# A graph network on one core: the no-edge penalty made on GpSimd in the second layer instead of on ScalarE in the first

## The chip, the cores and the metric

The kernel runs on one core of a Trainium2 chip. The metric is the device time of one launch in microseconds. A core has five engines with instruction streams of their own: TensorE (PE in the profile, its weight loads PEld), VectorE (DVE), ScalarE (ACT), GpSimd (POOL) and SyncE (SP, which here only starts DMA transfers). They wait for each other by semaphores.

## The reference

There are 6250 nodes with 128 features and 206250 edges. Four graph networks follow one another; after each, its result is added to the nodes' rows and a layer norm is taken.

```python
x = layernorm(x + L0(x, ..., src, dst, edge_type))   # two relational layers
x = layernorm(x + L1(x, src, dst))                   # x + sum of neighbours, to the source
x = layernorm(x + L2(x, edges, ...))                 # attention over the edges
x = layernorm(x + L3(x, edge_attr, src, dst))        # sum of x[src] + attributes, to the destination
```

In L2 an edge has the score e = leaky(s_from[src] + s_to[dst]), and the softmax over the edges of one destination first takes the greatest score:

```python
seg_max = segment_max(e, dst);  e_exp = exp(e - seg_max[dst])
alpha = e_exp / segment_sum(e_exp, dst)[dst]
```

## The kernel before

Nodes are cut into 49 tiles of 128. The kernel turns the edges into dense tables of counts: for each tile of 128 nodes a 128 x 6272 table in fp16, by source and by destination. The later networks are matrix products with these tables. To find the greatest score in L2, a penalty of 1e34 in bf16 is laid against each pair of nodes without an edge, so there is a third table, `no_edge_penalty` (`k.pen_d`): 0 where a count is at least one, and 1e34 where it is 0. Each table has 49 x 128 x 6272 elements in device memory.

The stages run one after the other, with a barrier between them: `phase_prepare`; `phase_first` (the first relational layer, which also makes the tables); `phase_second` (the second relational layer); the sum to the source; the attention; the edge sum. Programs named `wide` serve inputs with too many edges in a place and are not run here.

**The first layer** (`phase_first`, names with f_) runs 49 tiles. GpSimd gathers 35 rows of 128 a tile by indirect DMA (L643); the gathers of a group wait for edge records that SP loads (L627), and these for PE to have done the same group of the tile before. PE adds the rows up (L756) and between the groups sorts the edges: ranks (L662, L665), keys (L688, L730), counts (L700, L705). ScalarE evicts the counts by source (L857) and stores them. To get the counts by destination, PE turns seven blocks of 128 x 128 at a time into the PSUM bank `f_pm` (`turn_counts`, L723). ScalarE then (`move_turned`, L811 to L822) copies the bank to `by_dst` (L816), makes the penalty from the same bank by Relu(-1e34 x count + 1e34) (L817), drains (L818), gives the bank back (`by_dst_moved`) and starts two DMA stores (L821). The bank serves the keys and the hidden rows too, so PE waits for `by_dst_moved` ahead of its next use.

**The second layer** (`phase_second`, names with g_) runs 49 tiles too. PE gathers rows by one-hot products (L1177, four a batch), ScalarE moves them to SBUF (L1240), PE scatters them into PSUM by one-hot targets (L1197, 32 a batch), and at the tile's end transforms the sum (L1207). DVE makes the one-hot pieces (`piece`, L1270, five a tile, from rows that SP loads at L1138) and the targets (`targets`, L1279, four a batch, four batches ahead at most), and after its fourth batch closes the tile before (`close`, L1286 to L1296: scale, shift, relu, statistics). GpSimd gathers the one batch of leftover rows (L1161) once PE has scattered all of the tile before. The order is written out by hand in each engine's program.

Of the kernel before, what the change touches and what calls it, by code (L numbers as in the profile page):

```python
# [19 lines left out]
NT = -(-NODES // P)  # L20
NPAD = NT * P
# [37 lines left out]
SW = SEG * P  # L59
# [8 lines left out]
FAR = -1.0e34  # L68
# [457 lines left out]
def phase_first(nc, k):  # L526

    with ExitStack() as ctx:
        sb = lambda name, shape, dt=F32: ctx.enter_context(nc.sbuf_tensor(f"f_{name}", shape, dt))
        pb = lambda name, shape, dt=F32: ctx.enter_context(nc.psum_tensor(f"f_{name}", shape, dt))  # L530

        def sem(name):
            k.sems.append(nc.alloc_semaphore(name="f_" + name))
            return k.sems[-1]
# [40 lines left out]
        lastv = sb("last_values", [1, 4])  # L575
        FLIP_SLOTS = 4
        by_dst = sb("counts_by_destination", [P, FLIP_SLOTS, SW], F16)
        pen = sb("pen", [P, FLIP_SLOTS, SW], BF16)
        far = sb("far", [P, 1])
        one_row = sb("one_row", [1, P])  # L580

        acc = pb("acc", [P, 512])
# [5 lines left out]
        flipped = pm[:, :].bitcast(F16)[:, 0:SW]  # L588
# [6 lines left out]
        slot_uses = lambda g: len(range(g % FLIP_SLOTS, NSEG, FLIP_SLOTS))  # L595
# [210 lines left out]
        def _(e):  # L806
            e.dma_start(k.self_d, k.self_[:, :, :].rearrange("p t f -> p (t f)")).then_inc(self_out, 16)
            e.wait_ge(self_out, 16)
            e.wait_ge(blank, 2)

            def move_turned(t, g):  # L811

                w = g % FLIP_SLOTS
                e.wait_ge(turned, t * NSEG + (g + 1))
                e.wait_ge(by_dst_out[w], (t * slot_uses(g) + g // FLIP_SLOTS) * 32)
                e.activation(by_dst[:, w, :], flipped, ACT.Copy)  # L816
                e.activation(pen[:, w, :], flipped, ACT.Relu, bias=far[:, 0:1], scale=FAR)  # L817
                e.drain().then_inc(by_dst_moved, 1)  # L818
                e.wait_ge(by_dst_moved, t * NSEG + (g + 1))
                for to, row in ((k.cd_d[False], by_dst), (k.pen_d, pen)):  # L820
                    e.dma_start(to[bass.ds(t, 1), :, g * SW:(g + 1) * SW].rearrange("a p c -> (a p) c"), row[:, w, :])\  # L821
                     .then_inc(by_dst_out[w], 16)  # L822

            def tile(t, first):
                e.wait_ge(placed, t + 1)
# [41 lines left out]
            for g in range(QUARTERS, NSEG):  # L867
                move_turned(NT - 1, g)
            for i in range(FLIP_SLOTS):
                e.wait_ge(by_dst_out[i], NT * slot_uses(i) * 32)  # L870
# [5 lines left out]
        def _(e):  # L876
# [150 lines left out]
            e.memset(far[:, :], -FAR).then_inc(blank, 1)  # L1027
            e.wait_ge(ring, GROUPS)

            def tile(t, first, final):  # L1030
# [60 lines left out]
def phase_second(nc, k):  # L1091

    with ExitStack() as ctx:
        sb = lambda name, shape, dt=F32: ctx.enter_context(nc.sbuf_tensor(f"g_{name}", shape, dt))
        pb = lambda name, shape, dt=F32: ctx.enter_context(nc.psum_tensor(f"g_{name}", shape, dt))

        def sem(name):
            k.sems.append(nc.alloc_semaphore(name="g_" + name))
            return k.sems[-1]
# [15 lines left out]
        gps = pb("gps", [P, GBANKS, 512])  # L1115
        agg = pb("agg", [P, 512])

        x_in, hl_made, hl_out = sem("x_in"), sem("hl_made"), sem("hl_out")
        srow_in = [sem(f"srow_in{i}") for i in range(SPIECES)]
        s_made, g_ps, g_sb, o_made, scattered = sem("s_made"), sem("g_ps"), sem("g_sb"), sem("o_made"), sem("scattered")  # L1120
# [2 lines left out]
        turn = sem("turn")  # L1123
# [7 lines left out]
        @block.sync  # L1131
        def _(e):
            def run():
                e.dma_start(k.x[:, :, :], k.ins["x"].rearrange("(t p) f -> p t f", p=P)).then_inc(x_in, 16)

                def piece(t, i):

                    e.dma_start(srow[:, i, :], k.srow_d[bass.ds(t, 1), i * SPIECE:(i + 1) * SPIECE, :]  # L1138
                                .rearrange("a c p -> (a c p)").partition_broadcast(P)).then_inc(srow_in[i], 16)

                for i in range(SPIECES):
                    piece(0, i)
                e.wait_ge(hl_made, NSEG)
                e.dma_start(k.hl_d.rearrange("(t p) f -> p t f", p=P), hl[:, :, :]).then_inc(hl_out, 16)
                with e.Fori(0, NT - 1) as t:
                    for i in range(SPIECES):
                        e.wait_ge(s_made, t * SPIECES + (i + 1))
                        piece(t + 1, i)
                e.wait_ge(hl_out, 16)

            only(e, k, False, run)

        @block.gpsimd
        def _(e):
            def run():
                e.wait_ge(hl_out, 16)
                with e.Fori(0, NT) as t:
# [3 lines left out]
                    e.indirect_dma_start(  # L1161
                        out=grow[:, gslot(LASTB), LEFT - BATCHES[LASTB][0], :], out_offset=None, in_=k.hl_d,
                        in_offset=bass.IndirectOffsetOnAxis(ap=lcur[:, 0:1], axis=0)).then_inc(left_in, 16)

            only(e, k, False, run)

# [1234 lines left out]
```

## Time and profile before

| what | us |
|---|---|
| median of the timed runs (5462.9 to 5470.41) | 5463.11 |
| span of the profiled execution | 6552.0 |
| PE busy in it | 4572.2 (70%) |
| DVE busy | 3824.8 (58%) |
| ACT busy | 2467.8 (38%) |
| POOL busy | 2455.4 (37%) |

The profile is of one execution, and this one is 1089 us longer than the median of the timed runs; it has to be read with that in mind. A row of a timeline gives start, duration, engine, line, operation, output and inputs, and in brackets how long the engine stood idle before it and for whom. "Issue" there is a wait for nothing that the trace shows. The granted clock is the share of TensorE's full speed that the chip allowed: 1.00 is 2.4 GHz, 0.50 is 1.2 GHz.

### The profile page before, as it was taken

The page shows a single profiled execution, that of the slowest core. Times are in us where ns is not written, and L with a number is a line of the kernel's source. Part 1 is how long each engine was busy: PE and PEld are TensorE (multiplying, and loading weights), DVE is VectorE, ACT ScalarE, POOL GpSimd, SP SyncE. Part 2 cuts the span into 40 slices and gives each one's busy share as a digit, 9 for nine tenths or more (in the row PEclk, how much of TensorE's full clock was granted, in tenths as well). Part 3 has the DMA queues.
Part 4 walks back from the last instruction along what each step waited for, and adds up shares of the span by engine and source line. Part 5 has one row for each costly group of instructions (what it writes and reads, how often), then busy time and mean ns, then how long its engine had stood idle before and what let it go on. Part 6 is the DMA issues. An engine that isn't in the chain of part 4 may idle for free. (4 is left out here: it accounts for less than half of the span.)

```text
span 6552.0 us, 158080 instructions
## 1 busy us (share of the span) xinstructions
PE 4572.2 (70%) x54120; PEld 3412.4 (52%) x54121; DVE 3824.8 (58%) x8449; ACT 2467.8 (38%) x3932; POOL 2455.4 (37%) x2046
## 2 busy tenths in 40 slices
PE   5465666566665565666656499999989566666879
PEld 2244444444444444444444366666655366666768
DVE  4155555545554555555545566666650689999942
ACT  2123333223322323333323366666620355555700
POOL 0444454444544454444544000000000067777700
PEclk8777777777777777777777699999999777888889
DMA  5444444444444444444444422222259333444378
GB/s 196 141 127 142 142 146 144 132 131 132 147 135 135 142 141 141 140 138 147 143 136 140 143 77 79 77 79 76 79 186 300 105 148 148 157 157 157 108 238 282
DMA packets 678650, 935.71 MB, mean 143 GB/s; under 512 B 150867, under 2 KB 573374, under 8 KB 672542
## 3 DMA queue, kind: packets, MB, share of 16 engines
q1 hardware_dynamic: 469222, 545.66, 26.3%
q10 hardware_dynamic: 152888, 273.31, 11.4%
q0 software_dynamic: 56448, 115.72, 7.1%
q8 instruction: 32, 0.52, 0.0%
q14 instruction: 60, 0.49, 0.0%
HBM read 653.23 MB, written 281.17 MB: 143 GB/s over the span
## 5 line engine op out<-in xcount | busy, mean ns | idle before, releaser
L643 POOL DMA_INDIRECT f_rows<-table,f_recs x1715 | 1659.7, 968 | 1868.5 <-DMA f_recs<-edge_records 1209.6
L756 PE MATMUL f_acc<-f_rows,f_hot 128*128 128x264 f32 x3430 | 1126.6, 490 | 111.4 <-issue 62.8
L756 PEld LDWEIGHTS f_acc<-f_rows,f_hot 128*128 128x128 f32 x3430 | 815.4, 247 | 295.4 <-issue 95.0
L2083 PE MATMUL a_psum<-state_and_spare,a_weights 128*128 (+1 forms) x4802 | 662.0, 308 | 290.0 <-POOL a_weights L2033 165.6
L2033 POOL TENSOR_TENSOR a_weights<-a_powers,a_counts 128x896 f32<-128x896 f16 x245 | 730.4, 2988 | 284.6 <-ACT a_powers L2123 263.6
L2083 PEld LDWEIGHTS a_psum<-state_and_spare,a_weights 128*128 128x128 f32 x4802 | 651.8, 224 | 303.7 <-issue 204.7
L1240 ACT ACTIVATE g_grow<-g_gps 128x512 f16<-128x512 f32 x1225 | 667.1, 595 | 343.0 <-PE g_gps L1177 342.5
L816 ACT ACTIVATE f_counts_by_destination<-f_pm 128x896 f16<-128x896 f16 x343 | 314.6, 917 | 1225.7 <-PE f_pm L723 822.6
L1197 PE MATMUL g_zps<-g_ohot,g_grow 32*128 32x256 f16 x19992 | 655.1, 269 | 0.4 <-issue 0.4
L1279 DVE TENSOR_SCALAR g_ohot<-count,slot_target 128x256 f16<-128x256 f16 x2499 | 537.4, 282 | 151.3 <-PE g_zps L1197 151.1
L1021 DVE TENSOR_TENSOR state_and_spare<-f_count_up,f_key 128x2048 f16<-128x2048 f16 x196 | 349.8, 1785 | 455.9 <-PE f_cnt L705 377.1
L910 DVE TENSOR_TENSOR f_put_row<-f_sort,f_by_cell 128x490 f16<-128x490 f32 x196 | 130.6, 666 | 750.6 <-PE f_sort L665 467.7
L705 PE MATMUL f_cnt<-f_dhot,state_and_spare 32*128 32x32 f16 x9604 | 225.2, 182 | 482.8 <-issue 482.4
L1197 PEld LDWEIGHTS g_zps<-g_ohot,g_grow 32*128 32x128 f16 x19992 | 457.7, 93 | 158.2 <-issue 119.1
L1161 POOL DMA_INDIRECT g_grow<-high_low_rows,g_lcur x49 | 46.4, 946 | 1137.4 <-PE g_zps L1197 994.9
L705 PEld LDWEIGHTS f_cnt<-f_dhot,state_and_spare 32*128 32x128 f16 x9604 | 165.2, 95 | 576.1 <-issue 546.8
L857 ACT ACTIVATE state_and_spare<-f_cnt 128x512 f16<-128x512 f32 (+1 forms) x784 | 326.4, 502 | 233.9 <-issue 223.4
L2202 DVE SCALAR_TENSOR_TENSOR a_powers<-a_psum,a_leaky_from,a_diag 128x896 f32 (+1 forms) x343 | 379.1, 1142 | 59.0 <-POOL a_weights L2033 35.5
L1177 PE MATMUL g_gps<-g_hl,g_shot 128*128 128x256 f16 (+1 forms) x2450 | 378.6, 276 | 35.1 <-DVE g_shot L1270 35.1
L688 PE MATMUL f_pm<-f_put_row,state_and_spare 128*52 128x96 f16 x1960 | 147.4, 236 | 309.0 <-issue 235.0
L2121 ACT ACTIVATE a_powers<-a_powers,a_leaky_from x245 | 252.8, 1032 | 279.8 <-DVE a_powers L2202 277.6
L817 ACT ACTIVATE f_pen<-f_pm,f_far 128x896 bf16<-128x896 f16 x343 | 343.7, 1002 | 0.0
(280 smaller groups left out, 6329.3 us busy)
## 6 DMA issues: line engine op xcount, KB each, us to landing
f_rows<-in_edge_attr SPq DMA_DIRECT2D x343, 320.0 KB
g_srow<-slot_sources SPq DMA_DIRECT2D x245, 320.0 KB
counts_by_destination_f<-f_counts_by_destination ACTq DMA_DIRECT2D x343, 224.0 KB
no_edge_penalty<-f_pen ACTq DMA_DIRECT2D x343, 224.0 KB
s_ring<-counts_by_destination_f SPq DMA_DIRECT2D x98, 784.0 KB
a_pen<-no_edge_penalty SPq DMA_DIRECT2D x49, 1568.0 KB, 9.9
a_counts<-counts_by_source_f SPq DMA_DIRECT2D x49, 1568.0 KB, 6.8
e_ring<-counts_by_source_f SPq DMA_DIRECT2D x343, 224.0 KB, 3.7
```

What stands on the lines that cost most here:

```text
L643: e.indirect_dma_start(out=rows[:, j, 0:D], out_offset=None, in_=k.table_d[0], in_offset=bass.IndirectOffsetOnAxis(ap=recs[:, j, 4:5].bitc ...
L705: m = e.matmul(cnt[:, u, j * QW:(j + 1) * QW], shot[q, b % 2, j, :], dhot[q, lo + j, :], start=False, stop=j == n - 1)
L756: m = e.matmul(acc[:, 0:GW], hot[:, j, :], rows[:, j, :], start=j == 0, stop=j == SLOTS - 1)
L817: e.activation(pen[:, w, :], flipped, ACT.Relu, bias=far[:, 0:1], scale=FAR)
L1021: e.tensor_tensor(shot[:, b % 2, 0:n, :], repeat(count_up[:, 0:P], n), spread(key[:, 1, lo:lo + n], P), ALU.is_equal).then_inc(shot_made, 1)
L1177: m = e.matmul(gps[:, h % GBANKS, c % 2 * 2 * D:(c % 2 + 1) * 2 * D], shot[:, c // SPIECE, c % SPIECE * P:(c % SPIECE + 1) * P], rows, sta ...
L1197: m = e.matmul(zps[:, u, 0:RELATIONS * QW], grow[s, gslot(b), i, q * D:(q + 1) * D], ohot[s, oslot(b), i, :], start=c == 0 and q == 0, sto ...
L1240: e.activation(grow[:, gslot(b), PAIRS[h][0] % BATCH:(PAIRS[h][1] - 1) % BATCH + 1, :], gps[:, h % GBANKS, :].rearrange("p (i f) -> p i f" ...
L1279: m = e.tensor_scalar(ohot[:, oslot(b), i, :], k.count16[:, 0:RELATIONS * QW], k.key_r[:, bass.ds(t, 1), c:c + 1].rearrange("p a c -> p (a ...
L2033: e.tensor_tensor(weights[:, j, :].rearrange("p (i c) -> p i c", c=P), powers[:, bass.ds(n & 3, 1), :].rearrange("p a (i c) -> p (a i) c", ...
L2083: m = e.matmul(psum[:, 4 + i // 3, i % 3 * (D + 4):i % 3 * (D + 4) + D + 1], weights[:, j, i * P:(i + 1) * P], k.msg[:, bass.ds(hb * SEG + ...
L2202: e.scalar_tensor_tensor(powers[:, bass.ds(n & 3, 1), :].rearrange("p a c -> p (a c)"), bank2(0)[:, 0:SW], leaky_from[:, 2, b:b + 1], leak ...
```

## The change

The penalty leaves `move_turned`: ScalarE copies the bank once, signals on that instruction without a drain, and starts one store. In the second layer, SP loads the stored counts of a tile whole into one of two buffers (`counts_then_penalty`, `far`), GpSimd overwrites them in place by the penalty (is the count equal to 0, times 1e34) in one instruction, and SP stores the result. SP's loop does `counts(t + 1)` after its second piece and `penalties(t)` after its fourth. GpSimd's loop is unrolled by two for the two buffers.

```diff
@@ phase_first, scalar @@
                 e.wait_ge(turned, t * NSEG + (g + 1))
-                e.wait_ge(by_dst_out[w], (t * slot_uses(g) + g // FLIP_SLOTS) * 32)
-                e.activation(by_dst[:, w, :], flipped, ACT.Copy)
-                e.activation(pen[:, w, :], flipped, ACT.Relu, bias=far[:, 0:1], scale=FAR)
-                e.drain().then_inc(by_dst_moved, 1)
+                e.wait_ge(by_dst_out[w], (t * slot_uses(g) + g // FLIP_SLOTS) * 16)
+                e.activation(by_dst[:, w, :], flipped, ACT.Copy).then_inc(by_dst_moved, 1)
                 e.wait_ge(by_dst_moved, t * NSEG + (g + 1))
-                for to, row in ((k.cd_d[False], by_dst), (k.pen_d, pen)):
-                    e.dma_start(to[...], row[:, w, :]).then_inc(by_dst_out[w], 16)
+                e.dma_start(k.cd_d[False][...], by_dst[:, w, :]).then_inc(by_dst_out[w], 16)
...
@@ phase_second @@
+        far = sb("counts_then_penalty", [P, 2, NPAD], F16)
...
@@ phase_second, sync @@
+                def counts(t):
+                    e.wait_ge(cd_in, t * 16)
+                    e.sem_inc(sp_turn, 1)
+                    e.wait_ge(pen_out, (t - 1) * 16)
+                    e.sem_inc(sp_turn, 1)
+                    e.dma_start(far[t & 1], k.cd_d[False][t]).then_inc(cd_in, 16)
+                def penalties(t):
+                    e.wait_ge(pen_made, t + 1)
+                    e.sem_inc(sp_turn, 1)
+                    e.dma_start(k.pen_d[t], far[t & 1]).then_inc(pen_out, 16)
+                e.dma_start(far[:, 0, :], k.cd_d[False][0, :, :]).then_inc(cd_in, 16)
                 with e.Fori(0, NT - 1) as t:
                     for i in range(SPIECES):
                         e.wait_ge(s_made, t * SPIECES + (i + 1))
                         piece(t + 1, i)
+                        if i == 1:
+                            counts(t + 1)
+                        if i == 3:
+                            penalties(t)
+                penalties(NT - 1)
+                e.wait_ge(pen_out, NT * 16)
...
@@ phase_second, gpsimd, in each tile behind the gather @@
+                    e.wait_ge(cd_in, (t + 1) * 16)
+                    e.sem_inc(turn, 1)
+                    e.tensor_scalar(far[:, w, :].bitcast(BF16), far[:, w, :], 0.0, -FAR, ALU.is_equal, ALU.mult).then_inc(pen_made, 1)
```

(The slices of the DMA statements are shortened here.) On ScalarE, in the first tile of the first layer, between two evictions of counts by source, before:

```order
L857 ACTIVATE state_and_spare<-f_cnt 128x16x32 x4
L860 DMA counts_by_source_f<-state_and_spare 128x2048
L816 ACTIVATE f_counts_by_destination<-f_pm 128x896
L817 ACTIVATE f_pen<-f_pm,f_far 128x896
L821 DMA counts_by_destination_f<-f_counts_by_destination 128x896
L821 DMA no_edge_penalty<-f_pen 128x896
```

and after, at the same place up to the next eviction (f_cnt is the PSUM of counts, f_pm the bank of turned counts):

```order
L852 ACTIVATE state_and_spare<-f_cnt 128x16x32 x4
L855 DMA counts_by_source_f<-state_and_spare 128x2048
L814 ACTIVATE f_counts_by_destination<-f_pm 128x896
L816 DMA counts_by_destination_f<-f_counts_by_destination 128x896
L852 ACTIVATE state_and_spare<-f_cnt 128x16x32 x4
```

One activation and one DMA issue less stand between two evictions. On GpSimd, the loop of the second layer, before (REGISTER_ALU rows count and set waits):

```order
L1157 UNCONDITIONAL_BRANCH
L1157 ISA
L1159 REGISTER_ALU
L1161 DMA g_grow<-high_low_rows,g_lcur 128x256
L1157 REGISTER_ALU
L1157 COMPARE_AND_BRANCH
```

and after, one of its loop's two tiles (g_grow is the batch of gathered rows):

```order
L1191 UNCONDITIONAL_BRANCH
L1191 ISA
L1181 REGISTER_ALU
L1183 DMA g_grow<-high_low_rows,g_lcur 128x256
L1187 REGISTER_ALU
L1189 TENSOR_SCALAR g_counts_then_penalty<-g_counts_then_penalty 128x6272
L1180 REGISTER_ALU
```

The new instruction stands behind the gather of its own tile and ahead of the next tile's gather.

## Rows read from the trace of the kernel before

**Rows 1.** One line's instructions: durations ns min/median/max, first and last start us.

```profile
L643 POOL DMA_INDIRECT f_rows<-table,f_recs x1715: 942/947/2225, 229.5 to 3612.2; - x191
...
L816 ACT ACTIVATE f_counts_by_destination<-f_pm x343: 917/917/918, 369.9 to 3706.2; 128x896 f16<-128x896 f16 x172
```

**Rows 2.** Waits of PE, 400 to 3600 us: us in total, times, longest us.

```profile
PE f_cnt L705 <- issue: 474.5, 588, 2.0
...
PE f_cnt L700 <- ACT state_and_spare L857: 134.2, 80, 9.5
PE f_pm L688 <- ACTq L818: 70.4, 15, 11.3
...
PE f_sort L662 <- issue: 2.3, 3, 1.2
```

**Rows 3.** Timeline of GpSimd in the first layer: start us, us, line, [idle before].

```profile
2017.64 0.95 POOL L643 DMA_INDIRECT f_rows<-table,f_recs  x1 [0.30 <-issue]
2018.89 0.95 POOL L643 DMA_INDIRECT f_rows<-table,f_recs  x1 [0.30 <-issue]
```

**Rows 4.** Windows, second layer: busy us of PE, PEld, DVE, ACT, POOL; clock, DMA, GB/s.

```profile
4000.00:4200.00 200.00, 194.77 (x4344) 137.11 (x4338) 137.91 (x587) 132.90 (x239) 8.52 (x9) 1.00 0.26 77
```

**Rows 5.** Timeline of the second layer where a tile begins.

```profile
4204.81 0.95 POOL L1161 DMA_INDIRECT g_grow<-high_low_rows,g_lcur  x1 [20.96 <-PE g_zps L1197]
...
4207.38 0.35 DVE L1286 SCALAR_TENSOR_TENSOR g_h<-g_agg,norm,self_term 128x128 f32<-128x128 f32 x1 [3.06 <-PE g_agg L1207]
...
4207.85 0.29 DVE L1289 TENSOR_TENSOR g_h<-g_h,bn_scale 128x128 f32<-128x128 f32 x1
...
4209.88 0.55 DVE L1270 TENSOR_SCALAR g_shot<-g_srow,partition_plus_one 128x1280 f16<-128x1280 f16 x1
...
4210.35 1.65 DVE L1279 TENSOR_SCALAR g_ohot<-count,slot_target 128x256 f16<-128x256 f16 x8
...
4213.13 0.61 PE L1177 MATMUL g_gps<-g_hl,g_shot 128*128 128x256 f16 x4
...
4213.67 1.05 PE L1197 MATMUL g_zps<-g_ohot,g_grow 32*128 32x256 f16 x32
```

**Rows 6.** ScalarE's groups, 400 to 3600 us: count, busy us, mean ns, idle before.

```profile
L817 ACT ACTIVATE f_pen<-f_pm,f_far 128x896 bf16<-128x896 f16 x320 | 320.6, 1002 | 0.0
L857 ACT ACTIVATE state_and_spare<-f_cnt 128x512 f16<-128x512 f32 (+1 forms) x732 | 305.9, 504 | 213.0 <-issue 213.0
```

**Rows 7.** GpSimd's groups over the whole trace, same columns.

```profile
L329 POOL IOTA desc<- 128x3328 f32 x1 | 2.9, 2910 | 0.0
...
L340 POOL IOTA count<- 128x1568 f16 x1 | 1.4, 1438 | 0.0
...
L325 POOL TENSOR_SCALAR_AFFINE_SELECT ident<-identz 128x128 f32<-128x128 f32 x1 | 0.3, 294 | 0.2 <-POOL eps L323 0.2
```

**Rows 8.** GpSimd's copy L2021: durations ns min/median/max.

```profile
L2021 POOL COPY a_powers<-state_and_spare x7: 929/937/1313, 5138.9 to 5205.6; 128x896 f32 x7
```

**Rows 9.** Timeline of the attention: GpSimd and DVE on SBUF at once.

```profile
5601.32 6.68 DVE L2173 CUSTOM_DVE_ANT_0 a_pen<-self_term,a_pen 128x6272 bf16<-128x6272 f32 x1
...
5617.34 3.79 POOL L2033 TENSOR_TENSOR a_weights<-a_powers,a_counts 128x896 f32<-128x896 f16 x2 [1.05 <-ACT a_powers L2123]
...
5619.27 8.40 DVE L2173 CUSTOM_DVE_ANT_0 a_pen<-self_term,a_pen 128x6272 bf16<-128x6272 f32 x1
...
5622.18 7.24 POOL L2033 TENSOR_TENSOR a_weights<-a_powers,a_counts 128x896 f32<-128x896 f16 x1 [1.05 <-ACT a_powers L2123]
...
5631.92 1.89 POOL L2033 TENSOR_TENSOR a_weights<-a_powers,a_counts 128x896 f32<-128x896 f16 x1 [2.49 <-ACT a_powers L2123]
```

**Rows 10.** Windows in the attention, columns as in rows 4.

```profile
5605.00:5606.00 1.00, 0.23 (x3) 0.04 (x1) 1.00 (x1) 0.00 (x0) 1.00 (x1) 1.00 0.00 0
...
5609.00:5610.00 1.00, 0.10 (x1) 0.11 (x1) 1.00 (x2) 0.16 (x1) 1.00 (x2) 0.50 0.00 0
...
5614.00:5615.00 1.00, 1.00 (x7) 1.00 (x6) 0.42 (x1) 1.00 (x3) 0.90 (x2) 0.50 0.80 197
```

More of the change, by code:

```diff
@@ L577, in phase_first @@
         by_dst = sb("counts_by_destination", [P, FLIP_SLOTS, SW], F16)
-        pen = sb("pen", [P, FLIP_SLOTS, SW], BF16)
-        far = sb("far", [P, 1])
         one_row = sb("one_row", [1, P])
@@ L808, in _ @@
             e.wait_ge(self_out, 16)
-            e.wait_ge(blank, 2)
+            e.wait_ge(blank, 1)
             def move_turned(t, g):
@@ L814, in move_turned @@
                 e.wait_ge(turned, t * NSEG + (g + 1))
-                e.wait_ge(by_dst_out[w], (t * slot_uses(g) + g // FLIP_SLOTS) * 32)
-                e.activation(by_dst[:, w, :], flipped, ACT.Copy)
-                e.activation(pen[:, w, :], flipped, ACT.Relu, bias=far[:, 0:1], scale=FAR)
-                e.drain().then_inc(by_dst_moved, 1)
+                e.wait_ge(by_dst_out[w], (t * slot_uses(g) + g // FLIP_SLOTS) * 16)
+                e.activation(by_dst[:, w, :], flipped, ACT.Copy).then_inc(by_dst_moved, 1)
                 e.wait_ge(by_dst_moved, t * NSEG + (g + 1))
-                for to, row in ((k.cd_d[False], by_dst), (k.pen_d, pen)):
-                    e.dma_start(to[bass.ds(t, 1), :, g * SW:(g + 1) * SW].rearrange("a p c -> (a p) c"), row[:, w, :])\
-                     .then_inc(by_dst_out[w], 16)
+                e.dma_start(k.cd_d[False][bass.ds(t, 1), :, g * SW:(g + 1) * SW].rearrange("a p c -> (a p) c"), by_dst[:, w, :])\
+                 .then_inc(by_dst_out[w], 16)
             def tile(t, first):
@@ L869, in _ @@
             for i in range(FLIP_SLOTS):
-                e.wait_ge(by_dst_out[i], NT * slot_uses(i) * 32)
+                e.wait_ge(by_dst_out[i], NT * slot_uses(i) * 16)
             e.wait_ge(srow_out, NT * 16)
@@ L1026, in _ @@
             e.memset(key_t[:, :, :], 0.0).then_inc(blank, 1)
-            e.memset(far[:, :], -FAR).then_inc(blank, 1)
             e.wait_ge(ring, GROUPS)
@@ L1116, in phase_second @@
         agg = pb("agg", [P, 512])
+        far = sb("counts_then_penalty", [P, 2, NPAD], F16)
+        cd_in, pen_made, pen_out, sp_turn = sem("cd_in"), sem("pen_made"), sem("pen_out"), sem("sp_turn")
         x_in, hl_made, hl_out = sem("x_in"), sem("hl_made"), sem("hl_out")
@@ L1144, in run @@
                 e.dma_start(k.hl_d.rearrange("(t p) f -> p t f", p=P), hl[:, :, :]).then_inc(hl_out, 16)
+                def counts(t):
[3 more added lines that the diff above has]
+                    e.sem_inc(sp_turn, 1)
+                    e.dma_start(far[:, bass.ds(t & 1, 1), :].rearrange("p a c -> p (a c)"),
+                                k.cd_d[False][bass.ds(t, 1), :, :].rearrange("a p c -> (a p) c")).then_inc(cd_in, 16)
+                def penalties(t):
+                    e.wait_ge(pen_made, t + 1)
+                    e.sem_inc(sp_turn, 1)
+                    e.dma_start(k.pen_d[bass.ds(t, 1), :, :].rearrange("a p c -> (a p) c"),
+                                far[:, bass.ds(t & 1, 1), :].rearrange("p a c -> p (a c)").bitcast(BF16)).then_inc(pen_out, 16)
+                e.dma_start(far[:, 0, :], k.cd_d[False][0, :, :]).then_inc(cd_in, 16)
                 with e.Fori(0, NT - 1) as t:
@@ L1156, in run, with tile @@
                 e.wait_ge(hl_out, 16)
-                with e.Fori(0, NT) as t:
+                def tile(t, w):
                     e.wait_ge(idx_made, t + 1)
@@ L1163, in run @@
                         in_offset=bass.IndirectOffsetOnAxis(ap=lcur[:, 0:1], axis=0)).then_inc(left_in, 16)
+                    e.wait_ge(cd_in, (t + 1) * 16)
+                    e.sem_inc(turn, 1)
+                    e.tensor_scalar(far[:, w, :].bitcast(BF16), far[:, w, :], 0.0, -FAR, ALU.is_equal, ALU.mult).then_inc(pen_made, 1)
+                with e.Fori(0, NT // 2) as half:
+                    tile(half * 2, 0)
+                    tile(half * 2 + 1, 1)
+                tile(NT - 1, 0)
             only(e, k, False, run)
```

## The prediction

> **What bounds the kernel now.** First the extents of the stages. In the profiled execution (span 6552.0 us) the first layer's tile loop runs from 229.5 us, its first gather, to 3706.2 us, its last turn of counts: 3477 us for 49 tiles [rows 1]. The median of the timed runs is 5463.11 us, 1089 us shorter than the span, so something in the profiled execution is stretched, and the next view says what: the list of PE's waits in the first layer. Its longest entry is 474.5 us of "issue" ahead of L705, waits for nothing that the trace shows [rows 2]; the nine such entries of that stretch, of which rows 2 hold the first and the last, add up to 912 us of 3200. That is nearly the missing 1089 us, so I read the timed first layer as the profiled one without these gaps. If all the rest of the kernel takes in a timed run what it takes in the trace, 6552 - 3477 = 3075 us, then 2388 us are left for the first layer; less the 93 us from the end of the last gather (3613.2 us) to the last turn, that is 2295 / 49 = 46.8 us a tile, where the trace has 69.1. GpSimd cannot go below 35 gathers of 1.25 us from start to start, 43.8 us a tile [rows 3]. So the timed first layer stands about 3 us a tile above GpSimd's floor. What fills the 3 us is a chain in which PE waits for ScalarE: 134.2 us for the eviction L857 and 70.4 us for the drain L818 behind the penalty [rows 2]. The sum below is therefore made on the span where it concerns the second layer, which has no such gaps, and on the 46.8 us where it concerns the first.
>
> In the second layer PE is busy 194.77 of 200 us at full granted clock, with DMA at 0.26 of its engines [rows 4]. GpSimd has nothing there but one gather a tile of 0.95 us, ahead of which it stands idle for 20.96 us, so a tile takes 21.9 us [rows 5]. PE is the bound, and DVE must keep ahead of it.
>
> **The change, part by part.** *Taken from ScalarE in the first layer:* 343 activations L817 of 1002 ns, which is 7.0 us a tile, and as many issues of the penalty's DMA [rows 6]. With them each turn of the bank f_pm is handed back about 1 us sooner. ScalarE is far from full (its two largest groups take 626 us of 3200 [rows 6]), so only what PE waits for counts. Bounds: nothing, if GpSimd with its real latencies sets the 46.8 us; and 49 x (46.8 - 43.8) = 147 us, if all the excess is the chain and all of it goes. I see no way in which less work there costs time. I take half, **-75 us**, as the waits of rows 2 name ScalarE but name other releasers as well. Behind that chain GpSimd's gathers are next late. The 78.7 MB of penalties leave the first layer's DMA, whose transfers are waited for only through the records; I count that at nothing.
>
> *Added on SP in the second layer:* two transfers of 1568 KB a tile and four waits. The counts of tile t+1 are asked for a tile ahead. Queued behind the wait for pen_made is only piece 4 of the next tile, wanted a tile later. Cost 0; the cover is the 21.9 us of a tile, and DMA has three quarters of its time free [rows 4]. If the cover were gone, a late piece would stop DVE's L1270.
>
> *Added on GpSimd:* one compare-and-multiply over 128x6272 a tile, behind the gather, so from about 4205.76 + 0.30 = 4206.06 us in the tile of rows 5. The trace has no such instruction on GpSimd. Its rows for others: IOTA of 3328 elements takes 2910 ns and of 1568 takes 1438 ns, 0.836 ns an element and 127 ns fixed; the AFFINE_SELECT, one input and a compare, 294 ns for 128, so 1.30 ns an element [rows 7]; the COPY 937 ns for 896, 0.90 ns [rows 8]; the two-input product, alone, 1.89 us for 896, 1.97 ns [rows 9]. For 6272 elements: 5.8 us at the copy's rate, 8.3 at the select's, 12.5 at the product's. I take **8.3 us**, since the select is the row that compares, and keep 5.8 and 12.5 as ends. The Trainium skill (GPSIMD Engine Reference, 4.1 Engine selection) calls one-input work on GpSimd roughly line-rate; by it the instruction would sit at the copy's end, and the forecast would be 5462 us. The trace agrees for the copy; no row shows it for a compare.
>
> GpSimd's time in itself is free: 8.3 + 1.3 us of a 21.9 us tile. What is not free is what happens to DVE meanwhile. In the attention layer a DVE instruction with two SBUF operands (L2173) takes 6.68 us, but 8.40 where it is issued at 5619.27 while GpSimd's two products run until 5621.13; and GpSimd's next product, issued at 5622.18 in the middle of it, takes 7.24 us instead of 1.89 and ends 1.75 us after it [rows 9]. So the two take turns, each for a whole instruction. The Trainium skill (SBUF — State Buffer, Who interferes with whom) says the same of two-input instructions, in which the trace agrees, and adds that DVE's single-input instructions in the two-port modes, tensor_scalar among them, are shut out too; no row here shows the latter, and the sum does not need it.
>
> In the second layer DVE waits for PE's L1207 just when GpSimd would begin, runs L1286 at 4207.38 (one operand in PSUM), and comes at 4207.85 to L1289, which has two SBUF operands [rows 5]. From there it stands until 4206.06 + D. Behind L1289 are the close, the piece L1270 and the targets L1279; today the piece is ready at 4210.43 and PE's L1177 that reads it starts at 4213.13, 2.7 us later; the first four targets are ready about 4211.2 and their L1197 starts at 4213.67, 2.5 us later [rows 5]. So the cover is 4207.85 + 2.5 = 4210.3 us, and PE loses S = D - 4.3 us a tile. After that DVE catches up (it spends 1.65 us on eight targets, PE 0.61 + 1.05 us on each four [rows 5]), so the loss does not grow, but PE has no slack in which to win it back. With D = 8.3: S = 4.0 us, x 49 = **+196 us**. Ends: D = 5.8, 1.5 us, +74 us; D = 12.5, 8.2 us, +402 us; and 0 if the instructions don't shut each other out.
>
> *The clock.* PE's granted clock is 1.00 (2.4 GHz) throughout today. After PE stopped at 5605.2 it was at 1.00 there, and at 0.50 (1.2 GHz) by 5609; it stayed low until 5615, well after PE was at work again [rows 10]. PE had stood for 4.7 us there; here it would stand for 4.0, with 0.6 us of L1177 inside. If the clock falls in each tile and stays low for some 5 us, PE loses half of it, 2.5 us x 49 = 122 us more. I leave it out of the forecast and count it in the range.
>
> The sum: 5463 - 75 + 196 = **5584 us**. That is against the median; on the profiled span it would be 6552 + 196 us, less what the first layer's stretched chain gives back there.
>
> **The rivals.** *A, faster: the instruction is short and the chain gives all.* At D = 5.8 us the stall is 74 us, and with 147 us won in the first layer the time is 5390 us. For it: PE's waits on ScalarE are the largest that name an engine; GpSimd's copy is quick. It decides from where the stall costs less than the first layer gives: D under 5.8 us at -75, under 7.3 us at -147. *B, faster: no turns are taken.* DVE's 128x128 instruction gets through beside a one-input instruction on GpSimd: 5463 - 75 = 5388 us. For it: rows 9 show two inputs on both sides. Against it: the wait there is for whole instructions. *C, slower still: a long instruction and the low clock.* D = 12.5: 402 + 122 - 75 = 5912 us. For it: the product is GpSimd's only arithmetic between tensors in the trace, and the select's rate rests on 128 elements. *N, nothing moves:* GpSimd sets the first layer, -0, and the stall at the short end of D, 0 to 74 us: 5463 to 5537 us; within 0.2% only if the stall is hidden or just paid for.
>
> **How the numbers follow.** Forecast with D between 6.3 and 11 us: 0.50. C: 0.12. A and B: 0.28 together. N: 0.10, of it 0.06 within 0.2%. A measurement of this kernel tells some 0.2% (11 us) from no change. Faster: A, B and a little of the rest, 0.30; same 0.08; slower 0.62. Range: from B and A, 5370, leaving 0.08 below (no turns taken and the whole chain given back, 5316 us), to 5780, the forecast with the low clock and an instruction near 9.5 us, leaving 0.12 above.
>
> **What the next profile would show.** L817 and its DMA are gone from ScalarE, and the tile loop of the first layer is shorter; a shortening in the profiled execution is only partly one in the timed, as its "issue" gaps can shrink too. GpSimd has 49 instructions at the new line; their mean is D, and 8.3 us is right if it stands between 7 and 10. DVE's L1289 should be stretched from 0.29 us to some 6 us, and PE should wait for DVE once a tile, S = D - 4.3. If L1289 keeps its 0.29 us, B holds. If the granted clock in the second layer is below 1.00, the low clock is paid. The prediction is wrong if PE's busy time in the second layer stays at 0.97 with a tile of 21.9 us, or if the first layer gives back more than 150 us, which would mean that GpSimd's 1.25 us is not the floor of the timed runs.

## The result, and the profile after

| | before | after |
|---|---|---|
| median of the timed runs, us | 5463.03 | 6323.84 (6318.54 to 6327.69) |
| ratio | | 1.157 [1.155, 1.158] |
| span of the profiled execution, us | 6552.0 | 6316.8 |

The change makes the kernel 861 us slower. The forecast was 5584 us (+121), its range ended at 5780. Slower is right, the size is not. The profiled execution of before was a disturbed one; the same kernel profiled again spans 5467.0 us (experiment `before_again`), and the first layer is compared with that one.

The groups of instructions of after (line, engine, operation, output and inputs, count | busy us, mean ns | idle before, and who ended it):

```profile
L641 POOL DMA_INDIRECT f_rows<-table,f_recs x1715 | 1685.6, 983 | 698.7 <-issue 651.0 <-DMA f_recs<-edge_records 46.5 <-PE f_acc L754 1.2
L1189 POOL TENSOR_SCALAR g_counts_then_penalty<-g_counts_then_penalty 128x6272 bf16<-128x6272 f16 x49 | 1047.7, 21381 | 3.2 <-DMA g_counts_then_penalty<-counts_by_destination_f 1.9
...
L1320 DVE TENSOR_TENSOR g_h<-g_h,bn_scale 128x128 f32<-128x128 f32 x49 | 903.4, 18436 | 6.0
L1208 PE MATMUL g_gps<-g_hl,g_shot 128*128 128x256 f16 (+1 forms) x2450 | 429.5, 303 | 796.4 <-DVE g_shot L1301 796.4
```

L1189 is the new instruction. It takes 21.38 us, 3.4 ns an element, where the dearest row of before was 1.97 ns [rows 9]. L1320 is L1289 of before, which took 0.29 us [rows 5]; it now stands 18.4 us. And PE waits 796.4 us for the one-hot pieces of DVE, 33.5 of them once, at the stage's start.

The extents of three lines of after (durations ns min/median/max, first and last start us):

```profile
L641 POOL DMA_INDIRECT f_rows<-table,f_recs x1715: 938/944/2192, 229.9 to 2468.6; - x191
...
L814 ACT ACTIVATE f_counts_by_destination<-f_pm x343: 917/917/917, 312.7 to 2541.1; 128x896 f16<-128x896 f16 x172
...
L1183 POOL DMA_INDIRECT g_grow<-high_low_rows,g_lcur x49: 946/1032/1049, 2589.0 to 4540.8; - x49
```

L1183, the gather of leftovers, comes once a tile, so a tile of the second layer takes (4540.8 - 2589.0) / 48 = 40.66 us, where `before_again` has (3699.0 - 2658.3) / 48 = 21.68 between its gathers L1161. One such tile in the timeline of after, the counterpart of [rows 5]:

```profile
3476.86 21.38 POOL L1189 TENSOR_SCALAR g_counts_then_penalty<-g_counts_then_penalty 128x6272 bf16<-128x6272 f16 x1
...
3478.37 0.35 DVE L1317 SCALAR_TENSOR_TENSOR g_h<-g_agg,norm,self_term 128x128 f32<-128x128 f32 x1 [3.06 <-PE g_agg L1238]
...
3478.84 19.21 DVE L1320 TENSOR_TENSOR g_h<-g_h,bn_scale 128x128 f32<-128x128 f32 x1
...
3479.53 0.61 PE L1208 MATMUL g_gps<-g_hl,g_shot 128*128 128x256 f16 x4
...
3481.06 0.61 PE L1208 MATMUL g_gps<-g_hl,g_shot 128*128 128x256 f16 x4
...
3499.78 0.55 DVE L1301 TENSOR_SCALAR g_shot<-g_srow,partition_plus_one 128x1280 f16<-128x1280 f16 x1
...
3500.40 1.03 PE L1208 MATMUL g_gps<-g_hl,g_shot 128*128 128x256 f16 x4 [16.22 <-DVE g_shot L1301]
...
3507.74 0.61 PE L1208 MATMUL g_gps<-g_hl,g_shot 128*128 128x256 f16 x4
```

It is the sequence the prediction wrote down, with a longer instruction. L1317, with an operand in PSUM, gets through. L1320, with two operands in SBUF, stands from 3478.84 until 0.2 us before the end of GpSimd's instruction at 3498.24. Only then come the rest of the close and the piece L1301 for which PE has waited 16.22 us.

Windows of after (busy us of PE, PEld, DVE, ACT, POOL; granted clock, DMA share, GB/s), first the counterpart of [rows 4], then the stall of that tile:

```profile
3400.00:3600.00 200.00, 116.02 (x2282) 76.97 (x2275) 165.50 (x319) 70.09 (x126) 107.27 (x11) 0.79 0.35 118
...
3486.00:3487.00 1.00, 0.00 (x0) 0.00 (x0) 1.00 (x1) 0.00 (x0) 1.00 (x1) 1.00 0.00 0
...
3492.00:3493.00 1.00, 0.00 (x0) 0.00 (x0) 1.00 (x1) 0.00 (x0) 1.00 (x1) 0.50 0.00 0
...
3505.00:3506.00 1.00, 1.00 (x21) 0.48 (x14) 0.18 (x1) 0.00 (x0) 0.00 (x0) 0.50 1.02 375
```

PE's busy share falls from 0.97 to 0.58. While PE stands, the granted clock goes from 1.00 to 0.50, and it is still at 0.50 at 3505, after PE has been back at work for 5 us. The price is in the timeline: the four products L1208 of a batch take 1.03 us after the stall and 0.61 ahead of it. At full clock a batch follows the last after 1.53 us (L1208 at 3479.53 and at 3481.06), so the fourth batch from 3500.40 on would start at 3504.99; it starts at 3507.74, where L1208 takes 0.61 us again. That is 2.75 us in this tile.

### The profile page after: what moved, and what is told of

Read it like the earlier page. It is cut to its first block and busy times, and to the rows that moved or that the text cites. A ratio compares the mean times of both kernels' runs of the same rounds, so it can differ in the third digit from the quotient of the medians.

```text
span 6316.8 us, 157486 instructions
## 1 busy us (share of the span) xinstructions
PE 4405.6 (70%) x54120; PEld 3284.4 (52%) x54121; DVE 4729.3 (75%) x8448; ACT 2159.1 (34%) x3589; POOL 3535.7 (56%) x2095
## 5 line engine op out<-in xcount | busy, mean ns | idle before, releaser
L754 PE MATMUL f_acc<-f_rows,f_hot 128*128 128x264 f32 x3430 | 1053.1, 465 | 318.5 <-DVEq L957 152.3
L1189 POOL TENSOR_SCALAR g_counts_then_penalty<-g_counts_then_penalty 128x6272 bf16<-128x6272 f16 x49 | 1047.7, 21381 | 3.2 <-DMA g_counts_then_penalty<-counts_by_destination_f 1.9
L754 PEld LDWEIGHTS f_acc<-f_rows,f_hot 128*128 128x128 f32 x3430 | 755.9, 229 | 478.9 <-issue 168.7
L1208 PE MATMUL g_gps<-g_hl,g_shot 128*128 128x256 f16 (+1 forms) x2450 | 429.5, 303 | 796.4 <-DVE g_shot L1301 796.4
L1320 DVE TENSOR_TENSOR g_h<-g_h,bn_scale 128x128 f32<-128x128 f32 x49 | 903.4, 18436 | 6.0
L1228 PE MATMUL g_zps<-g_ohot,g_grow 32*128 32x256 f16 x19992 | 737.6, 291 | 31.1 <-DVE g_ohot L1310 28.7
L1208 PEld LDWEIGHTS g_gps<-g_hl,g_shot 128*128 128x128 f16 x2450 | 208.8, 105 | 971.6 <-DVE g_shot L1301 776.9
L1228 PEld LDWEIGHTS g_zps<-g_ohot,g_grow 32*128 32x128 f16 x19992 | 493.0, 99 | 236.6 <-issue 115.4
L1183 POOL DMA_INDIRECT g_grow<-high_low_rows,g_lcur x49 | 50.5, 1031 | 992.3 <-PE g_zps L1228 992.3
L852 ACT ACTIVATE state_and_spare<-f_cnt 128x512 f16<-128x512 f32 (+1 forms) x784 | 326.3, 503 | 116.1 <-ACT f_counts_by_destination L814 114.3
L2204 DVE CUSTOM_DVE_ANT_0 a_pen<-self_term,a_pen 128x6272 bf16<-128x6272 f32 x42 | 313.3, 7459 | 0.0
L884 DVE TENSOR_TENSOR f_hot<-f_count_up,f_recs 128x640 f32<-128x640 f32 x343 | 280.4, 817 | 35.0 <-issue 24.9
```

The source lines that it names most:

```text
L754: m = e.matmul(acc[:, 0:GW], hot[:, j, :], rows[:, j, :], start=j == 0, stop=j == SLOTS - 1)
L1189: e.tensor_scalar(far[:, w, :].bitcast(BF16), far[:, w, :], 0.0, -FAR, ALU.is_equal, ALU.mult).then_inc(pen_made, 1)
L1208: m = e.matmul(gps[:, h % GBANKS, c % 2 * 2 * D:(c % 2 + 1) * 2 * D], shot[:, c // SPIECE, c % SPIECE * P:(c % SPIECE + 1) * P], rows, sta ...
L1228: m = e.matmul(zps[:, u, 0:RELATIONS * QW], grow[s, gslot(b), i, q * D:(q + 1) * D], ohot[s, oslot(b), i, :], start=c == 0 and q == 0, sto ...
L1320: e.tensor_tensor(h[:, :], h[:, :], k.bns[:, 1, :], ALU.mult)
```

## The experiments

**Where the time is.** Two runs put a part of the change back, and a third is the kernel before once more.

```diff
 transfers_only: phase_second, gpsimd
-                    e.sem_inc(turn, 1)
-                    e.tensor_scalar(far[:, w, :].bitcast(BF16), far[:, w, :], 0.0, -FAR, ALU.is_equal, ALU.mult).then_inc(pen_made, 1)
+                    e.sem_inc(pen_made, 1)
```

> The changed kernel without GpSimd's instruction; the two transfers a tile and their waits stay, and the raw counts are stored in the penalty's place, so the attention's maxima are not the reference's. Theory (GpSimd's instruction shuts DVE out of SBUF, and all else in the second layer is hidden): the second layer's tile is back at 21.7 us and only the first layer's gain is left, 5463 - 77 = 5386 us. Rival (a good part of the loss is the 3.1 MB a tile of transfers and SP's waits): the second layer's tile stays well above 21.7 us and the time is above 5463 us.

Measured: 5386.15 us, ratio 0.985 [0.984, 0.987]. The same view of its L1183:

```profile
L1183 POOL DMA_INDIRECT g_grow<-high_low_rows,g_lcur x49: 942/943/946, 2588.9 to 3631.8; - x49
```

A tile takes 21.73 us, 0.05 more than in `before_again`, so SP's transfers, waits and signals cost the second layer next to nothing, and the first layer gives 77 us. All of the loss, 6324 - 5386 = 938 us, is that one instruction's.

```diff
 second_layer_only: phase_first, scalar (the rest of move_turned as before too)
-                e.activation(by_dst[:, w, :], flipped, ACT.Copy).then_inc(by_dst_moved, 1)
+                e.activation(by_dst[:, w, :], flipped, ACT.Copy)
+                e.activation(pen[:, w, :], flipped, ACT.Relu, bias=far[:, 0:1], scale=FAR)
+                e.drain().then_inc(by_dst_moved, 1)
```

> The second layer of the changed kernel with ScalarE's penalty of the kernel before put back in the first layer, so the penalty is made twice. Theory: the first layer gains nothing, the second loses its 19 us a tile, 5463 + 931 = 6394 us. Rival (the first layer's gain is larger than the 77 us that I read off, with some of the loss elsewhere): well above 6420 us; if the first layer gave back nothing, 6324 us as in the changed kernel.

Measured: 6398.75 us, ratio 1.169 [1.167, 1.171]. Without the first layer's part the change costs 75 us more; the two halves add up.

`before_again` is the kernel before, unchanged.

> The kernel before, unchanged, for a second profiled execution. Theory (the issue gaps of PE in the first trace are that execution's own): a span near 5461 us, a first-layer tile of some 47 us, hardly any issue waits on PE. Rival (any profiled execution of it has them): a span near 6552 us.

Measured: 5468.71 us, span 5467.0. Its extents, and its gathers as a group:

```profile
L643 POOL DMA_INDIRECT f_rows<-table,f_recs x1715: 938/944/2250, 229.6 to 2519.5; - x191
...
L816 ACT ACTIVATE f_counts_by_destination<-f_pm x343: 917/917/918, 312.3 to 2608.8; 128x896 f16<-128x896 f16 x172
```

```profile
L643 POOL DMA_INDIRECT f_rows<-table,f_recs x1715 | 1666.3, 972 | 769.4 <-issue 639.2 <-DMA f_recs<-edge_records 121.5 <-PE f_acc L756 8.8
```

A first-layer tile takes (2519.5 + 0.95 - 229.6) / 49 = 46.75 us; the prediction had worked out 46.8 from a trace that showed 69.1. After, it takes 45.7, which is 51 us for 49 tiles. The last turn of counts moves from 2608.8 to 2541.1 us, 67.7 us, near the 77 of the timed runs; the 17 us beyond the 51 lie behind the last gather. PE's waits (total us, times, longest), first of `before_again` from 400 to 2500 us, then of after from 400 to 2450 us:

```profile
PE f_cnt L700 <- ACT state_and_spare L857: 251.1, 134, 2.9
PE f_acc L756 <- DVE f_rows L890: 166.8, 78, 3.6
PE f_acc L756 <- DVEq L962: 24.5, 41, 1.1
...
PE f_sort L672 <- DVE f_left L925: 18.3, 16, 1.3
...
PE f_pm L688 <- ACTq L818: 4.7, 14, 0.6
```

```profile
PE f_acc L754 <- DVEq L957: 145.5, 44, 3.5
PE f_acc L754 <- DVE f_rows L885: 116.4, 44, 2.8
PE f_cnt L698 <- ACT state_and_spare L852: 60.5, 77, 1.6
PE f_sort L670 <- DVE f_left L920: 57.1, 45, 1.7
```

PE waits 191 us less for ScalarE's eviction of the counts (L857, now L852), and 110 us more for DVE (L890, L962 and L925, now L885, L957 and L920). What is left, 81 us, is near the 67.7 gained, so DVE is what PE finds late next. GpSimd waits 75 us less for the records (121.5 to 46.5), which SP loads once PE has done a group.

**What makes the instruction long.** Thirteen instructions of GpSimd, each waited for before the next, stand ahead of the last stage of the kernel before:

```diff
+                lambda: e.tensor_scalar(a.bitcast(BF16), a, 0.0, -FAR, ALU.is_equal, ALU.mult),
+                lambda: e.tensor_scalar(b.bitcast(BF16), a, 0.0, -FAR, ALU.is_equal, ALU.mult),
+                lambda: e.tensor_scalar(b.bitcast(BF16), a, 0.0, None, ALU.is_equal),
+                lambda: e.tensor_scalar(b, a, 1.0, None, ALU.mult),
+                lambda: e.tensor_scalar(b, a, 1.0, 0.0, ALU.mult, ALU.add),
+                lambda: e.tensor_scalar(s32[:, :], s32[:, :], 0.0, -FAR, ALU.is_equal, ALU.mult),
...
+                lambda: e.tensor_copy(b, a),
...
+                lambda: e.tensor_tensor(b, a, a, ALU.mult),
```

> The kernel before, with twelve instructions of 128x6272 and one of 128x896 put on GpSimd in the last stage, one after the other on scratch: it is there for their durations, not for its time. The instruction of the change took 21.38 us. Theory A (the compare costs): compare alone near 21 us, a plain multiply of the same size near the copy's 5.8 us, multiply and add below 12 us. Theory B (two operations in one instruction cost): compare alone and multiply alone each near 11 us, multiply and add near 21. Theory C (16-bit operands, or working in place, cost): the fp32 form near 6 to 10 us, or the form into another tile. Theory D (any tensor_scalar on GpSimd is at this rate): all near 21 us, only copy and memset quick. The 128x896 form: 3.1 us if the time is all in the elements.

Timeline of GpSimd in that kernel; L2295 to L2300 are the first six lines of the diff in order, L2301 a product alone in fp32:

```profile
5156.29 21.40 POOL L2295 TENSOR_SCALAR e_half<-e_half 128x6272 bf16<-128x6272 f16 x1
5177.77 21.71 POOL L2296 TENSOR_SCALAR e_half<-e_half 128x6272 bf16<-128x6272 f16 x1
5199.57 16.43 POOL L2297 TENSOR_SCALAR e_half<-e_half 128x6272 bf16<-128x6272 f16 x1
5216.08 16.56 POOL L2298 TENSOR_SCALAR e_half<-e_half 128x6272 f16<-128x6272 f16 x1
5232.72 5.90 POOL L2299 TENSOR_SCALAR e_half<-e_half 128x6272 f16<-128x6272 f16 x1
5238.71 21.35 POOL L2300 TENSOR_SCALAR e_full<-e_full 128x6272 f32<-128x6272 f32 x1
5260.14 16.08 POOL L2301 TENSOR_SCALAR e_full<-e_full 128x6272 f32<-128x6272 f32 x1
5276.28 5.41 POOL L2302 COPY e_half<-e_half 128x6272 f16<-128x6272 f16 x1
...
5290.56 10.64 POOL L2305 TENSOR_TENSOR e_half<-e_half 128x6272 f16<-128x6272 f16 x1
```

The instruction is as long in another stage, beside other work (21.40), into another place (21.71) and in fp32 (21.35), so neither the second layer around it, nor working in place, nor the type is the cause. Nor is the compare by itself: a product alone takes 16.56, a compare alone 16.43. Multiply and add in one instruction takes 5.90, near the copy's 5.41. So the operations in the instruction decide, and an operation more can be quicker. None of the four theories foresaw these times together, and why they are so is open: only these forms were measured.

**What the long instruction does to DVE.** In `close_later` DVE's close moves from behind the fourth batch to behind the ninth, so that what meets the instruction is the targets, which read one operand from SBUF.

```diff
-                        if b == OSLOTS - 2 and not first:
+                        if b == 8 and not first:
                             close(t - 1)
```

> The changed kernel with DVE's close of the tile before (the instructions with two SBUF operands) moved from behind the fourth batch of targets to behind the ninth, so that what DVE has next while GpSimd works is the one-hot piece and the targets, one SBUF operand each in 16 bits. Theory 1 (these are shut out too, as the Trainium skill's rule on the two-port modes has it): a piece or target of some 19 us a tile, time as the changed kernel's or a little less, 6250 to 6324 us. Theory 2 (only two-operand instructions are shut out): pieces and targets go on until the close, five batches or 7.6 us later, and the stall falls from 16 to about 9 us a tile: some 5950 us.

Measured: 6155.15 us. Timeline:

```profile
3474.99 21.38 POOL L1189 TENSOR_SCALAR g_counts_then_penalty<-g_counts_then_penalty 128x6272 bf16<-128x6272 f16 x1
...
3477.89 19.80 DVE L1310 TENSOR_SCALAR g_ohot<-count,slot_target 128x256 f16<-128x256 f16 x8 [4.00 <-PE g_zps L1228]
...
3496.96 1.89 PE L1228 MATMUL g_zps<-g_ohot,g_grow 32*128 32x256 f16 x32 [14.11 <-DVE g_ohot L1310]
...
3500.88 0.29 DVE L1320 TENSOR_TENSOR g_h<-g_h,bn_scale 128x128 f32<-128x128 f32 x1
```

L1320 is at 0.29 us again, and eight targets that take 1.65 us [rows 5] take 19.80. So it was never L1320 in particular: one-operand fp16 instructions are shut out as well, and most of the loss stays. The time lies below the 6250 us that was the least expected. A tile takes (4375.0 - 2579.4) / 48 = 37.41 us, 3.25 less than in the changed kernel: 2.1 us are PE's shorter wait, 14.11 rather than 16.22, and the rest fits a shorter low clock, at 0.90 already in the window from 3500 to 3501 us, 3 to 4 us after PE is back. That DVE's one-operand instructions are shut out is what the Trainium skill (SBUF — State Buffer, Who interferes with whom) says of DVE's single-input instructions in the two-port modes; here the delay is 18.15 us. That the targets run in such a mode no row shows by itself.

The next four runs vary the length and the pieces. `seven_pieces` cuts the instruction into seven of 896 columns:

```diff
-                    e.tensor_scalar(far[:, w, :].bitcast(BF16), far[:, w, :], 0.0, -FAR, ALU.is_equal, ALU.mult).then_inc(pen_made, 1)
+                    for g in range(NSEG):
+                        row = far[:, w, g * SW:(g + 1) * SW]
+                        m = e.tensor_scalar(row.bitcast(BF16), row, 0.0, -FAR, ALU.is_equal, ALU.mult)
+                    m.then_inc(pen_made, 1)
```

> The changed kernel with GpSimd's instruction cut into seven of 128x896, one behind the other. Theory (the two take turns instruction by instruction): DVE gets one instruction in between two of GpSimd's; it waits about 3 us for each and has done seven by the end of the 21.5 us, so most of the stall stays, less the few instructions: 6150 to 6320 us. Rival (only the length of one instruction counts, DVE falls behind by 3 us at most): below 5600 us. Second rival (GpSimd's queue holds the turn until it is empty): 6324 us or more, no DVE instruction in between.

Measured: 5514.34 us, ratio 1.011 [1.008, 1.013]. The theory that most of the stall stays was wrong, and the first rival's time held. Timeline:

```profile
3097.96 23.02 POOL L1191 TENSOR_SCALAR g_counts_then_penalty<-g_counts_then_penalty 128x896 bf16<-128x896 f16 x7
...
3099.32 3.67 DVE L1313 TENSOR_SCALAR g_ohot<-count,slot_target 128x256 f16<-128x256 f16 x8
...
3119.95 0.29 DVE L1323 TENSOR_TENSOR g_h<-g_h,bn_scale 128x128 f32<-128x128 f32 x1
```

Eight targets take 3.67 us rather than 1.65. L1323, the two-operand instruction that stood 18.4 us in the change (L1320 there), takes 0.29 us though it comes inside the last piece, which runs until 3120.98. The third piece, and three targets in it one by one:

```profile
3104.40 3.27 POOL L1191 TENSOR_SCALAR g_counts_then_penalty<-g_counts_then_penalty 128x896 bf16<-128x896 f16 x1
...
3104.49 0.94 DVE L1313 TENSOR_SCALAR g_ohot<-count,slot_target 128x256 f16<-128x256 f16 x1
...
3105.74 0.28 DVE L1313 TENSOR_SCALAR g_ohot<-count,slot_target 128x256 f16<-128x256 f16 x1
...
3106.72 1.03 DVE L1313 TENSOR_SCALAR g_ohot<-count,slot_target 128x256 f16<-128x256 f16 x1
```

A target at the piece's start or near its end is held, one in its middle is not. So DVE gets in during a slow piece, not in a gap between two, and the prediction's "each for a whole instruction" does not hold here. Over the layer, DVE's targets, one-hot pieces and the copy behind the close take 457 us more than in `before_again`, 1.3 us for each of the 343 slow pieces. GpSimd itself is the bound now: its gathers come every (3751.4 - 2585.6) / 48 = 24.29 us, 23.0 of them pieces. Against 21.73 us that is 49 x 2.56 = 125 us, and 5386 + 125 = 5511.

`quick_form` is to make the same bits by multiply and add, with the result written as an unsigned 16-bit number: a count of 0 gives 30711, whose bits read as bf16 are 1e34, and a count of 1 gives 0. A greater count gives a negative number; that it is written as 0 is the run's premise, and no time shows it.

```diff
-e.tensor_scalar(far[:, w, :].bitcast(BF16), far[:, w, :], 0.0, -FAR, ALU.is_equal, ALU.mult)
+e.tensor_scalar(far[:, w, :].bitcast(mybir.dt.uint16), far[:, w, :], -PEN_BITS, PEN_BITS, ALU.mult, ALU.add)
```

> The changed kernel with GpSimd's instruction in the form that took 5.90 us, multiply and add: the count times -30711 plus 30711, written as an unsigned 16-bit number, so that it is 30711 (the bits of 1e34 in bf16) for a count of 0 and 0 for all others. Theory (the whole loss is the length of that one instruction; of its length 5.1 us are covered, as 21.38 us cost a wait of 16.25): a wait of 0.8 us a tile, no fall of the clock, 5463 - 77 + 38 = 5424 us. By the prediction's own cover of 4.3 us: 1.6 us a tile, 5464 us. Rival (turns on SBUF cost more than the wait itself, by restarts of the chain and by the clock): above 5500 us.

Measured: 5433.71 us, ratio 0.995 [0.993, 0.996], a little below before and 10 us above the 5424 expected. Groups:

```profile
L1209 PE MATMUL g_gps<-g_hl,g_shot 128*128 128x256 f16 (+1 forms) x2450 | 378.5, 276 | 60.0 <-DVE g_shot L1302 60.0
...
L1190 POOL TENSOR_SCALAR g_counts_then_penalty<-g_counts_then_penalty 128x6272 uint16<-128x6272 f16 x49 | 266.7, 5444 | 2.6 <-DMA g_counts_then_penalty<-counts_by_destination_f 1.9
...
L1321 DVE TENSOR_TENSOR g_h<-g_h,bn_scale 128x128 f32<-128x128 f32 x49 | 170.5, 3479 | 6.0
```

One number of one line, 21.38 to 5.44 us, is worth 890 us. DVE still stands 3.5 us a tile, but PE waits only for what is beyond its cover. Its tile, by the same extents, takes 22.58 us, 0.85 more than in `transfers_only`; that is 42 of the 48 us between the two.

`quick_seven_pieces` cuts that quick instruction into seven in the same way.

> The same quick form cut into seven of 128x896. Theory (a wait of DVE is as long as one instruction, here some 0.9 us): hidden in DVE's four batches of lead, 5386 us, the time without any penalty instruction. Rival (each turn costs a fixed time, seven of them more than one): above quick_form.

Measured: 5480.49 us, ratio 1.003 [1.002, 1.004]. The 5386 us expected were wrong and the rival held: pieces cost more than the whole, the opposite of `seven_pieces`. Timeline:

```profile
3118.62 6.34 POOL L1192 TENSOR_SCALAR g_counts_then_penalty<-g_counts_then_penalty 128x896 uint16<-128x896 f16 x7
...
3120.66 4.44 DVE L1324 TENSOR_TENSOR g_h<-g_h,bn_scale 128x128 f32<-128x128 f32 x1
```

DVE stands until the last of seven pieces is done (3124.96 us); it finds no gap here. To tell whether that hangs on the two operands of L1324 or on the quick form, `quick_pieces_close_later` puts the targets in their way (the close behind the ninth batch, as above), and `quick_close_later` does it with the uncut quick instruction.

> The seven quick pieces (multiply and add, 896 columns each), with DVE's close moved from the fourth batch to the ninth, so that what meets the pieces are the targets, a single-input instruction. Two theories of why DVE found gaps between the slow pieces and none between the quick ones. By the operands: the instruction that found none reads two operands from SBUF, the targets read one; then the targets get in between pieces here, none of them is longer than about 1.3 us (0.9 us of a piece on top of its own 0.25), the loss is at most 0.3 us a tile, and the time is 5386 to 5405 us. By the form: quick pieces leave no gap for either; then one group of targets stands for about 4 to 6 us in each tile, PE waits 0.5 to 2 us for it, and the time is 5410 to 5485 us. (The extents of quick_seven_pieces: pieces 6.34 us together, DVE's two-operand instruction 4.44 us.)

> The same later close with the penalty in one quick instruction of 5.44 us. Both theories: one group of targets is shut out until the instruction ends, about 3.4 us longer than its own time; with the 3.9 us of cover that close_later shows (18.2 us of delay in DVE, 14.2 us of it in PE) PE waits little, and the time is 5386 to 5415 us, below quick_form's 5434 us, where the two-operand instruction in the close is the one that stands. If the later close itself costs something, 5434 us or more.

Measured: 5392.66 us, ratio 0.987 [0.985, 0.989], and 5390.76 us, ratio 0.985 [0.983, 0.987]. Timeline of the first:

```profile
3124.65 6.34 POOL L1192 TENSOR_SCALAR g_counts_then_penalty<-g_counts_then_penalty 128x896 uint16<-128x896 f16 x7
...
3127.20 5.25 DVE L1314 TENSOR_SCALAR g_ohot<-count,slot_target 128x256 f16<-128x256 f16 x8 [3.41 <-PE g_zps L1232]
```

The one-operand targets find no gap either: 5.25 us rather than 1.65, up to the pieces' end at 3130.99. So it is not the operands: these quick pieces leave DVE no gap, the slow ones do. Form and length are not told apart, as a quick piece, at 0.94 us, is shorter than the 1.3 us for which a slow one of as many elements holds DVE. The time I had put on this theory, 5410 to 5485 us, was wrong: 3.6 us of delay is less than the cover that the targets have, 18.15 - 14.11 = 4.0 us in `close_later`; `quick_close_later` held what was expected of it. With the close out of the way, GpSimd's quick instruction costs nothing: a tile of `quick_close_later` takes (3627.5 - 2584.7) / 48 = 21.73 us, as in `transfers_only`.

`penalty_on_dve` gives the penalty to DVE behind the eighth batch of a tile, and nothing to GpSimd:

```diff
+                        if b == 7:
+                            e.wait_ge(cd_in, (t + 1) * 16)
+                            row = far[:, bass.ds(t & 1, 1), :].rearrange("p a c -> p (a c)") if not first else far[:, 0, :]
+                            e.tensor_scalar(row.bitcast(BF16), row, 0.0, -FAR, ALU.is_equal, ALU.mult).then_inc(pen_made, 1)
```

> The changed kernel with the same instruction on DVE, behind the eighth batch of targets, in place of GpSimd. Theory (the loss is GpSimd's long instruction; DVE's takes some 2.2 us a tile by the rate of its 1280-element pieces, 0.55 us each, and DVE is four batches ahead there): hidden, 5386 us, faster than both kernels. Rival (PE is so near to DVE that each microsecond on DVE is paid): 49 x 2.2 = 108 us more, 5494 us.

Measured: 5398.16 us, ratio 0.987 [0.985, 0.989]. Its group:

```profile
L1338 DVE TENSOR_SCALAR g_counts_then_penalty<-g_counts_then_penalty (+1 forms) x49 | 87.6, 1787 | 5.0 <-DMA g_counts_then_penalty<-counts_by_destination_f 5.0
```

The same operation on the same 6272 elements takes DVE 1.79 us, a twelfth of GpSimd's 21.38, and DVE's slack hides it: a tile takes (3623.0 - 2580.3) / 48 = 21.72 us.

## Why the prediction was wrong

**The step that failed** is the price of GpSimd's instruction: "I take 8.3 us, since the select is the row that compares, and keep 5.8 and 12.5 as ends." It measures 21.38, beyond the upper end. The three ends were rates of other operations, and the one taken rested on 128 elements. What decides is neither the compare nor the number of inputs: a two-input product takes 10.64 us for 6272 elements and a one-input product 16.56. The copy's end was right for another form of the same instruction: 5.44 us with multiply and add. The sentence on the Trainium skill (GPSIMD Engine Reference, 4.1 Engine selection: one-input work is roughly line-rate) comes out the same way: the copy at 5.41 us and multiply-and-add at 5.90 agree with it, the other one-input forms do not, by three to four times, and the measurement decides.

**The term that was left out** is the low clock. The prediction priced it at 2.5 us a tile from [rows 10] and kept it for the range. With a stall of 16 us it came in the tile shown, at 2.75 us. `quick_form` bears out the other side: there PE waits 0.6 us at a time at most, and the granted clock from 3000 to 3200 us is 1.00.

**The chain of waits was right.** DVE's L1289 waits for GpSimd's whole instruction, PE waits for DVE once a tile, and S = D - 4.3: put D = 21.38 into it and it gives 17.1 us; PE's wait is 16.22. The 0.9 us are in the cover: L1320 loses 19.21 - 0.29 = 18.92 us, 2.46 less than D where the prediction had 1.79 (it comes 1.98 us after GpSimd has begun, and is let go 0.48 us before the record of GpSimd's instruction ends), and PE loses 2.70 less than that where it had 2.5. For `quick_form` the formula gives 1.1 us, and the spacing of gathers shows 0.85.

**The sum, with what was measured:** a tile 40.66 - 21.73 = 18.93 us longer, of which 16.2 is the stall and 2.75 the clock; x 49 = 928 us; less 77 for the first layer: 5463 + 928 - 77 = 6314, where 6324 was measured.

**The other terms.** The first layer's -75 us stands against -77 timed; as it was half of a bound of 147, so near a hit is luck. The tile of 46.8 us, read off a trace that was 1089 us too long, was right (46.75). Who is next late was not as forecast: the prediction named GpSimd's gathers, and PE's waits name DVE. The reason also moved: the drain L818, 70.4 us of waits [rows 2], is 4.7 in `before_again`, and the eviction L857, 134.2 there, is 251.1. SP's two transfers and four waits were put at nothing, and `transfers_only` shows that. Of the rivals, B (no turns taken) has fallen; its time, 5388, is near the 5391 of `quick_close_later`, where the stall is there but covered. A (a short instruction, and the whole chain given back) has fallen too: even at 5.44 us, in `quick_form`, the time is 5434 where A said 5390, as the first layer gives 77 us and not 147. N (nothing moves) has fallen. C had the right shape, a long instruction and the low clock, with an instruction that was still too short (12.5 us, 5912).

## What to carry to other kernels

A price for an instruction that the trace does not show has to come from the same operations on the same engine; on GpSimd one form took three to four times another on the same input, so a row with a similar name bounds nothing, and a look at the form by itself is worth more than a range. Free time on GpSimd is not free when DVE works on SBUF: count its instruction as a stall of DVE, ask which DVE instruction stands in the queue at that moment and how far ahead of its reader it is, and move that one before moving the work. And a stall of PE of many microseconds has to be priced with the clock that follows it, here a sixth on top.

## What the runs showed that was not expected

- On GpSimd, 128 x 6272: compare and multiply 21.4 us, a compare or a product alone 16.1 to 16.6, a product of two tensors 10.6, multiply and add 5.9 (5.44 with a 16-bit whole result), copy 5.4. fp32 and 16-bit operands took nearly the same time.
- A slow piece of 128 x 896, 3.3 us long, holds DVE's targets at its start and near its end, 1.3 us in all, and lets them work in its middle. The slow instruction of 128 x 6272 holds DVE's L1320 until 0.48 us before the end of its record, and quick pieces of 0.94 us hold it until the last is done, whether it reads one operand or two. Why is open.
- Seven quick pieces take 6.34 us against 5.44 for one, and leave DVE nothing: of the two forms, cutting helped only the slow one.
